# Attention over eight batches: the last heads of one batch run beside the first heads of the next, and the value products share the score buffers

## The chip, the core and the metric

The kernel runs on one core of one Trainium2 chip. The metric is the device time of one execution in microseconds (us). Engines are named as in the profile: PE is TensorE's matrix multiplication and PEld its weight loads, DVE is VectorE, ACT is ScalarE, POOL is GpSimd, SP is the queue that issues the DMAs. Each engine runs its own instruction stream and waits on semaphores for the others.

## The reference, cut to what matters

```python
def _L0_attn_ref(x, w_qkv, w_o):                    # x: (8, 544, 192), 12 heads of 64
    qkv = jnp.einsum('bpv,havn->bhapn', x, w_qkv)
    q, k, v = (qkv[:, :, 0], qkv[:, :, 1], qkv[:, :, 2])
    scores = jnp.einsum('bhqn,bhkn->bhqk', q, k) / scale
    attn = jax.nn.softmax(scores, axis=-1)
    out = jnp.einsum('bhqk,bhkn->bhqn', attn, v)
    out = out.transpose(0, 2, 1, 3).reshape(b, p, h * n)
    return jnp.einsum('bpi,ij->bpj', out, w_o)
...
    h = _L0_tok_ref(x, L0_tok_freq_bands, L0_tok_W)
    h = jnp.concatenate([h, txt], axis=1)
    h = h + _L0_attn_ref(_layernorm(h, axis=-1), L0_attn_w_qkv, L0_attn_w_o)
    h = h + _L0_ffn_ref(_layernorm(h, axis=-1), ...)
```

There are three phases, one after another, each over all eight batches: the token embedding, the attention and a soft mixture of experts. Only the attention is touched by the change.

## The kernel before, in words

`attn_phase` works batch by batch in a hardware loop (`Fori(0, NB)`), on 544 rows in five tiles (four of 128 and one of 32) and on twelve heads in six pairs. The work of a batch is cut into steps:

- TR: the normalised rows are transposed, in two parts. PE writes a score buffer, ACT and DVE copy it out as a high and a low part.
- QK(p, m): queries (m = 0) or keys (m = 1) of head pair p, ten matmuls into a score buffer. ACT copies the high part, DVE the low part, and SP then moves the pieces by DMA into the stacked operands `q_s`, `q_z` and `k_s` (function `stack`, L491: six DMAs after the queries, four after the keys).
- V(t): the values of row tile t for all heads, ten matmuls. Before the change they go to the two halves of the output buffer `at_o` for even t, and to the two transpose banks `at_bank` for odd t (`v_halves`, L454). Each half is copied out by ACT (high) and then DVE (low).
- S(n, i): the scores of head n for row tile i, four matmuls into a score buffer. DVE takes the maximum over the row, ACT the exponential with the sum.
- T(n, i): transposes of the exponentials through one of two banks, copied out by ACT (high) and DVE (low).
- PV(n, t): transposed exponentials times values, four matmuls per tile, all five tiles summed in `at_o`. ACT copies the sum out.
- Y(n): the projection of head n, ten matmuls, in a score buffer and a bank. DVE, ACT and POOL add it to the rows `h`.

There are two score buffers (`at_slot0` and `at_slot1`), and the users take them in turn, in the order of PE's steps: every second user gets the same buffer, and it has to wait until the user two before it has been copied out (`wait_slot_free`, L458). Banks are shared out in the same way.

The order of the steps is written out by hand in `ATTN_STAGES` (L313), one string per engine for even stages and one for odd stages. Stage n holds S of head n (one of S0 to S4 at a time), T and the first PV of head n-1 (`P0 P1`), the later PV and Y of head n-2 (`p2 p3 p4`, `Y`), one QK for the next pair (`Q`) and extra steps (`E`, from `extra_steps`): the V steps in stage 0, the layer norm of the next batch in stages 6 to 8, its TR in stage 10 and its QK(0, 0) and QK(0, 1) in stage 11. A batch has fourteen stages, 0 to 13: stage 0 has no T, PV and Y, stage 1 has only the T and first PV of head 0, and stages 12 and 13 hold only the T, PV and Y of heads 10 and 11. The loop branch stands at the end of stage 13. The first batch's TR and QK(0, m) run ahead of the loop (`PRO`, L365); in the last batch TR and QK(0, m) are made once more for a batch that doesn't come (`following = (b + 1) % NB`, L636).

S(n, 0) of an even head waits on PE for the stacked operands of its pair: `stacked[par].wait(pe, b, stack_count(n // 2))` (L774).

Of the kernel before, what the change touches and what calls it, by code (L numbers as in the profile page):

```python
# [20 lines left out]
ALU = mybir.AluOpType  # L21
# [26 lines left out]
class Tally:  # L48
# [252 lines left out]
def take_wait(eng, taken):  # L301
# [21 lines left out]
def attn_order(engine):  # L323


    steps = []
    for n in range(NH + 2):
        for token in ATTN_STAGES[engine][n % 2].split():
            name, i = token[0], int(token[1:] or 0)
            head = n - {"T": 1, "P": 1, "p": 2, "Y": 2}.get(name, 0)  # L330
            if name == "E":
                steps += extra_steps(n, i)
            elif name == "Q":
                if n // 2 + 1 < NP:
                    steps.append(("QK", n // 2 + 1, n % 2))
            elif 0 <= head < NH:
                steps.append(("Y", head) if name == "Y" else ("PV" if name in "pP" else name, head, i))
    return steps


def extra_steps(n, i):
# [3 lines left out]
    if n == 0:  # L345
        return [("V", i)]
    if n in (6, 7, 8):
        return [(("LS", "LM", "LA")[n - 6], i)]
    if n == 10 and i in (2, 3):
        return [("TR", i - 2)]  # L350
    if n == 11 and i in (2, 3):
        return [("QK", 0, i - 2)]
    return []


def attn_phase(nc, sem, h, aps):
# [5 lines left out]
    slot_of = {s: i for i, s in enumerate(x for x in steps if x[0] in ("TR", "QK", "S", "Y"))}  # L362
    bank_of = {s: i for i, s in enumerate(x for x in steps if x[0] in ("T", "Y"))}
    slot_users = list(slot_of)
    PRO = [("TR", 0), ("TR", 1), ("QK", 0, 0), ("QK", 0, 1)]  # L365
    qk_index = {s: i for i, s in enumerate(x for x in steps if x[0] == "QK")}
    NSLOT, NBANK = len(slot_of), len(bank_of)
    with ExitStack() as ctx:
# [43 lines left out]
        v_full = Tally(sem("at_v_full"), NTILE)  # L412
# [13 lines left out]
        pro_full = sem("at_pro_full")  # L426
        block = ctx.enter_context(nc.Block())

        def stack_count(p):

            return (p + 1) // 2 * STACK

        def pair_before(p):
            return (p - 1) % NP

        def full_wait(eng, it, step):
            if ahead(it):
# [13 lines left out]
        def slot_view(k, tq, width):  # L451
            return slots[k % 2][0:tq, :, 0:width]

        def v_halves(t):  # L454

            return [o_ps[:, a, :] for a in range(2)] if t % 2 == 0 else [banks[a][:, :] for a in range(2)]

        def wait_slot_free(eng, b, k):  # L458

            for back in range(1, NSLOT + 1):  # L460
                if (k - back) % NSLOT % 2 == k % 2:
                    break
            unit = slot_users[(k - back) % NSLOT]
            kind = unit[0]
# [927 lines left out]
```

## Time and profile before

| | us |
|---|---|
| median of 3 runs | 2632.05 |
| lowest and highest of the runs | 2631.26, 2632.74 |
| the profiled execution | 2633.86 |
| span of its trace | 2632.1 |
| attention, first S to last Y on PE | 611.73 to 1895.15 |
| PE busy, share of the span | 94% |

The trace's times count from the start of the span. PE is the busiest engine, but its share is a mean over the phases. What the attention waits for is read from the rows of one batch and of the turn from one batch to the next.

### The profile page before, as it was taken

What the parts mean: (1) busy time and instruction counts of PE and PEld (TensorE: products, weight loads), DVE (VectorE), ACT (ScalarE), POOL (GpSimd) and SP (SyncE); (2) the same over time, 40 slices, a digit from 0 to 9 for tenths busy, and PEclk for the clock granted to TensorE, in tenths of its full rate; (3) what the DMA queues carried; (4) which work ended last, traced back from release to release, by engine and by line L of the source; (5) the groups of instructions that cost most, each with busy time, mean ns of one, the idle gap of its engine ahead of it and who ended that gap; (6) DMA issues with size and microseconds to landing.
All of it is one profiled execution on the core that took longest, in us unless ns stands there. A gap on an engine that the chain in (4) does not pass through costs nothing. (4 is left out here: it accounts for less than half of the span.)

```text
span 2632.1 us, 50631 instructions
## 1 busy us (share of the span) xinstructions
PE 2463.6 (94%) x16424; PEld 2228.4 (85%) x16424; DVE 1775.5 (67%) x3345; ACT 1479.1 (56%) x3125; POOL 238.1 (9%) x371
## 2 busy tenths in 40 slices
PE   8999999977989999899999989999789999999999
PEld 8999999976878878788887878878668988898888
DVE  8988888855767767577676767767664355435543
ACT  4444444425767767677676767767564354435442
POOL 0000000000111111111111110111210011001000
PEclk9999999998999999999999999999989999999999
DMA  3000000012212222121221212122310000000000
GB/s 120 20 20 20 16 20 20 8 54 65 57 44 56 53 52 65 44 64 45 57 52 44 65 44 65 44 57 60 96 47 7 6 0 6 6 6 0 6 6 6
DMA packets 52332, 100.43 MB, mean 38 GB/s; under 512 B 9264, under 2 KB 13872, under 8 KB 50864
## 3 DMA queue, kind: packets, MB, share of 16 engines
q1 hardware_dynamic: 52144, 98.11, 14.4%
q8 instruction: 95, 1.56, 0.3%
q14 instruction: 93, 0.76, 0.1%
HBM read 26.49 MB, written 3.34 MB: 11 GB/s over the span
## 5 line engine op out<-in xcount | busy, mean ns | idle before, releaser
L228 PE MATMUL tok_acc<-tok_w,tok_feat 128*128 128x192 f32 x3456 | 565.5, 327 | 10.5 <-ACT tok_feat L183 10.5
L228 PEld LDWEIGHTS tok_acc<-tok_w,tok_feat 128*128 128x128 f32 x3456 | 564.0, 191 | 11.7 <-issue 10.5
L673 DVE TENSOR_REDUCE at_negmax<-at_slot 128x1 f32<-128x544 f32 (+1 forms) x480 | 341.8, 712 | 149.4 <-PE at_slot L781 148.2
L680 DVE TENSOR_TENSOR at_pt_l<-at_bank,at_pt_h 128x512 fp32r<-128x512 f32 (+3 forms) x672 | 364.0, 554 | 77.4 <-ACT at_pt_h L585 67.0
L578 ACT ACTIVATE at_prob<-at_slot,at_negmax 128x544 f32<-128x544 f32 (+1 forms) x480 | 341.5, 711 | 129.8 <-DVE at_negmax L673 128.7
L585 ACT ACTIVATE at_pt_h<-at_bank 128x512 fp32r<-128x512 f32 (+3 forms) x672 | 317.8, 488 | 116.0 <-PE at_bank L802 98.5
L802 PE MATMUL at_bank<-at_ident,at_prob 128*128 128x128 f32 (+1 forms) x1920 | 294.0, 275 | 31.4 <-DVE at_pt_l L680 29.0
L802 PEld LDWEIGHTS at_bank<-at_ident,at_prob 128*128 128x128 f32 (+1 forms) x1920 | 205.1, 131 | 71.4 <-issue 62.8
L541 POOL TENSOR_TENSOR h<-at_scaled,h 128x192 f32 (+1 forms) x288 | 162.7, 593 | 1132.9 <-ACT at_scaled L605 1132.9
L779 PE MATMUL at_slot<-at_k_s,at_q_s 128*128 128x272 f32 (+1 forms) x960 | 225.6, 317 | 22.5 <-issue 16.4
L183 ACT ACTIVATE tok_feat<-tok_turn 128x1024 f32<-128x1024 f32 x96 | 101.6, 1058 | 233.4 <-PE tok_acc L228 215.2
L814 PE MATMUL at_o<-at_pt_h,at_v_s 128*128 128x272 f32 x960 | 211.2, 301 | 0.0
L156 DVE SCALAR_TENSOR_TENSOR tok_turn<-tok_x,tok_freq,tok_whole 128x512 f32<-128x512 f32 x240 | 169.7, 748 | 46.4 <-ACT tok_feat L186 25.4
L781 PE MATMUL at_slot<-at_k_l,at_q_z 128*128 128x272 f32 (+1 forms) x960 | 199.5, 289 | 0.0
L814 PE MATMUL at_o<-at_pt_l,at_v_s 128*128 128x272 f32 x960 | 198.6, 288 | 0.0
L779 PEld LDWEIGHTS at_slot<-at_k_s,at_q_s 128*128 128x128 f32 (+1 forms) x960 | 133.9, 174 | 64.7 <-issue 37.1
L828 PE MATMUL at_slot<-at_wo,at_o_s 128*128 128x192 f32 x768 | 142.9, 329 | 11.1 <-ACT at_o_s L589 6.4
L814 PEld LDWEIGHTS at_o<-at_pt_h,at_v_s 128*128 128x128 f32 x960 | 148.6, 189 | 1.9
L814 PEld LDWEIGHTS at_o<-at_pt_l,at_v_s 128*128 128x128 f32 x960 | 150.3, 188 | 0.0
L781 PEld LDWEIGHTS at_slot<-at_k_l,at_q_z 128*128 128x128 f32 (+1 forms) x960 | 142.4, 174 | 3.0
L828 PEld LDWEIGHTS at_slot<-at_wo,at_o_s 128*128 128x128 f32 x768 | 122.5, 190 | 16.4 <-issue 8.0
L1208 DVE TENSOR_TENSOR ff_y<-ff_slot,ff_b 128x192 f32<-128x192 f32 x64 | 19.9, 353 | 172.3 <-PE ff_slot L1317 172.3
(181 smaller groups left out, 4300.7 us busy)
## 6 DMA issues: line engine op xcount, KB each, us to landing
at_k_s<-at_qk_h SPq DMA_DIRECT2D x196, 136.0 KB, 2.4
at_q_s<-at_qk_h SPq DMA_DIRECT2D x98, 136.0 KB, 2.3
at_q_s<-at_q_l SPq DMA_DIRECT2D x98, 136.0 KB, 2.4
at_q_z<-at_qk_h SPq DMA_DIRECT2D x98, 136.0 KB, 2.4
tok_x<-in_x_dram SPq DMA_DIRECT2D x40, 256.0 KB, 2.7
tok_w<-in_w_tok_dram SPq DMA_DIRECT2D x4, 1152.0 KB, 9.7
out_dram<-h SPq DMA_DIRECT2D x8, 384.0 KB, 2.7
at_prob<-in_w_qkv_dram SPq DMA_DIRECT2D x2, 1152.0 KB, 6.6
```

Of the source, the lines that this page charges most:

```text
L156: dve.scalar_tensor_tensor(turn[:, s, jj, :], x[:, c, :], freq[:, j:j + 1], whole[:, jj, :], ALU.mult, ALU.subtract).then_inc(turn_ok.sem, 1)
L228: last = pe.matmul(acc[t][:, 0:D], feat[:, s, kind, jj, t * P:(t + 1) * P], w[:, k, :], start=(k == 0), stop=(k == NKU - 1))
L541: pool.tensor_tensor(row, scaled[0:TQ[t], n % 2, t - 2, :], row, ALU.add).then_inc(pool_added.sem, 1)
L578: act.activation(prob[0:tq, n % 2, i, :].rearrange("p (a n) -> p a n", a=2), slot_view(slot_of[step], tq, HALF), ACT.Exp, bias=negmax[0:tq ...
L585: last = act.activation(dst, src, ACT.Copy)
L673: dve.tensor_reduce(negmax[0:tq, n, i:i + 1], slot_view(slot_of[step], tq, HALF), AXXY, ALU.max, negate=True).then_inc(max_ok.sem, 1)
L680: last = dve.tensor_tensor(dst, src, high.bitcast(F32), ALU.subtract)
L779: pe.matmul(slot[0:tq, a, 0:HALF], q_s[:, par, e, q], k_s[:, par, e, k], start=True, stop=False)
L781: last = pe.matmul(slot[0:tq, a, 0:HALF], q_z[:, par, e, q], k_l[:, par, k], start=False, stop=True)
L802: last = pe.transpose(bank[0:kw, t * P:(t + 1) * P], prob[:, n % 2, t, (i - 1) * P:(i - 1) * P + kw], ident[:, :])
L814: last = pe.matmul(o_ps[:, a, 0:HALF], v_s[:, t, n, :], pt[:, t, a * HALF:(a + 1) * HALF], start=(t == 0 and pt is pt_h), stop=(t == NTILE ...
L828: last = pe.matmul(dst, o_s[:, rows], wo[:, n, :], start=True, stop=True)
```

## The change

Fourteen stages of a batch become twelve. Stages 0 and 1 of a batch now hold also the T, PV and Y of heads 10 and 11 of the batch before (in the code, a step's `turn` is 1 where it is of the batch that follows). The loop body therefore begins at stage 2 and ends with stages 0 and 1 of the next batch, runs seven times, and is followed by stages 2 to 11 of the last batch and the remaining steps of heads 10 and 11, written out once more without a loop. Ahead of the loop stand TR, QK(0, m), and stages 0 and 1 of the first batch. The TR, QK(0, m) and layer norm for a batch after the last are gone.

The V steps move from stage 0 to stage 1 and from `at_o` and `at_bank` to the score buffers, one between each two S steps; a dummy user `D` (`("N",)`) takes a turn of the score buffers ahead of S1 without any work. Stages 2 to 11 keep their order.

```diff
 ATTN_STAGES = {
     "tensor": (
         "S0 p2 p3 E0 p4 S1 T0 T1 S2 T2 E1 Q T3 E2 S3 P0 T4 Y E3 S4 T5 E4 P1",
+        "S0 p2 p3 p4 E0 Q D S1 T0 E1 T1 S2 T2 E2 S3 T3 E3 T4 S4 E4 Y T5 P0 P1",
...
 def attn_order(engine):
     steps = []
-    for n in range(NH + 2):
-        for token in ATTN_STAGES[engine][n % 2].split():
+    for n in [*range(2, NH), 0, 1]:
+        following = 1 if n < 2 else 0
+        for token in ATTN_STAGES[engine][n if n < 2 else 2 + n % 2].split():
             name, i = token[0], int(token[1:] or 0)
             head = n - {"T": 1, "P": 1, "p": 2, "Y": 2}.get(name, 0)
+            turn = following - (head < 0)
+            head %= NH
...
-    if n == 0:
-        return [("V", i)]
+    if n == 1:
+        return [(1, ("V", i))]
...
     if n == 11 and i in (2, 3):
-        return [("QK", 0, i - 2)]
+        return [(1, ("QK", 0, i - 2))]
...
-            with sp.Fori(0, NB) as b:
-                for p in [*range(1, NP), 0]:
+            stack(-1, 1)
+            with sp.Fori(0, NB - 1) as b:
+                for p in (2, 3, 4, 5, 0, 1):
                     stack(b, p)
+            for p in range(2, NP):
+                stack(NB - 1, p)
...
                     elif kind == "V":
                         t = step[1]
-                        v_full.wait(act, b, t + 1)
+                        slot_wait(act, it, step)
+                        src = slot(step)[0:TQ[t], :, 0:6 * HD].rearrange("p a (h n) -> p a h n", n=HD)
...
                     elif kind == "V":
                         t = step[1]
-                        if t == 0:
-                            tr_l.wait(pe, b, 0)
-                            o_out.wait(pe, b, 0)
-                        elif t == 1:
-                            ptr_l.wait(pe, b, 0)
-                            scaled_ok.wait(pe, b, 0)
-                        else:
-                            v_l.wait(pe, b, t - 1)
+                        tr_l.wait(pe, it, 2)
...
-                                last = pe.matmul(v_halves(t)[a][0:TQ[t], 0:6 * HD], lhs[:, rows], rhs[:, cols],
+                                last = pe.matmul(out[0:TQ[t], a, 0:6 * HD], lhs[:, rows], rhs[:, cols],
...
                         if i == 0 and e == 0:
-                            stacked[par].wait(pe, b, stack_count(n // 2))
-                            proj_l.wait(pe, b, n)
+                            stacked_wait(pe, it, step, n // 2)
+                            done_wait(pe, it, step, proj_l, proj_low_at, ("QK", n // 2, 1))
...
-            with pe.Fori(0, NB) as b:
+            run(steps[pro:], -1, 1)
+            with pe.Fori(0, NB - 1) as b:
                 run(steps, b)
+            run(steps, NB - 1, 0)
```

The ACT, DVE and POOL loops change in the same way as PE's.

The first place is the end of stage 11 on PE. Before, the last matmuls of QK(0, 1) (`at_w1l`) are followed by PV steps of head 10 (`at_pt_h` and `at_pt_l`), the rest of which belong to stage 12:

```order
L766 MATMUL at_slot1<-at_x1s,at_w1l 128x272 x2
L814 MATMUL at_o<-at_pt_h,at_v_s 128x272 [waits at_ptr_l]
L814 MATMUL at_o<-at_pt_h,at_v_s 128x272
L814 MATMUL at_o<-at_pt_l,at_v_s 128x272 x2
L814 MATMUL at_o<-at_pt_h,at_v_s 128x272 [waits at_ptr_l]
```

After, one PV step stands between QK(0, 1) and the first scores of the next batch (`at_k_s,at_q_s`, line 856 of the changed file), which wait for the low part of the keys and for the stacked operands of pair 0:

```order
L843 MATMUL at_slot1<-at_x1s,at_w1l 128x272 x2
L890 MATMUL at_o<-at_pt_h,at_v_s 128x272 [waits at_ptr_l]
L890 MATMUL at_o<-at_pt_h,at_v_s 128x272
L890 MATMUL at_o<-at_pt_l,at_v_s 128x272 x2
L63 REGISTER_ALU
L63 REGISTER_ALU [waits at_exp_ok]
L856 MATMUL at_slot0<-at_k_s,at_q_s 128x272 [waits at_proj_l,at_stacked0]
L856 MATMUL at_slot0<-at_k_s,at_q_s 128x272
L858 MATMUL at_slot0<-at_k_l,at_q_z 128x272 x2
L890 MATMUL at_o<-at_pt_h,at_v_s 128x272 [waits at_ptr_l]
```

S(0, 0) of the next batch has moved in behind the first PV step, ahead of the other three.

The second place is the V steps on PE (`at_w0h,at_x0h` with 384 columns begin one). Before, in stage 0, V(2) goes to `at_o` and V(3) to the banks, with S(0, 3) between them:

```order
L755 MATMUL at_o<-at_w0h,at_x0h 128x384 [waits at_v_l]
L755 MATMUL at_o<-at_w0h,at_x0h 128x384
L755 MATMUL at_o<-at_w0h,at_x0l 128x384 x2
L755 MATMUL at_o<-at_w0l,at_x0h 128x384 x2
L755 MATMUL at_o<-at_w1h,at_x1s 128x384 x2
L755 MATMUL at_o<-at_w1l,at_x1s 128x384 x2
L62 REGISTER_ALU
L779 MATMUL at_slot0<-at_k_s,at_q_s 128x272 [waits at_exp_ok]
L779 MATMUL at_slot0<-at_k_s,at_q_s 128x272
L781 MATMUL at_slot0<-at_k_l,at_q_z 128x272 x2
L62 REGISTER_ALU
L755 MATMUL at_bank0<-at_w0h,at_x0h 128x384 [waits at_v_l]
```

After, in stage 1, the rows from the end of V(1) to the start of V(2), and `at_slot0` again for both:

```order
L832 MATMUL at_slot0<-at_w1l,at_x1s 128x384 x2
L875 MATMUL at_bank0<-at_ident,at_prob 128x128 [waits at_ptr_l,at_exp_ok]
L875 MATMUL at_bank0<-at_ident,at_prob 128x128 x3
L63 REGISTER_ALU
L856 MATMUL at_slot1<-at_k_s,at_q_s 128x272 [waits at_exp_ok]
L856 MATMUL at_slot1<-at_k_s,at_q_s 128x272
L858 MATMUL at_slot1<-at_k_l,at_q_z 128x272 x2
L63 REGISTER_ALU
L875 MATMUL at_bank1<-at_ident,at_prob 128x128 [waits at_ptr_l,at_exp_ok]
L875 MATMUL at_bank1<-at_ident,at_prob 128x128 x3
L63 REGISTER_ALU
L832 MATMUL at_slot0<-at_w0h,at_x0h 128x384 [waits at_tr_l,at_v_l]
```

All five V steps take `at_slot0` and S(1, 1) to S(1, 4) take `at_slot1`: each waits for the copies of the one before it. QK(1, 1) and S(1, 1) stand one after the other in `at_slot1`.

## Rows read from the trace of the kernel before

**Rows 1.** The page: busy time, share of the span, instructions of each engine.

```profile
PE 2463.6 (94%) x16424; PEld 2228.4 (85%) x16424; DVE 1775.5 (67%) x3345; ACT 1479.1 (56%) x3125; POOL 238.1 (9%) x371
```

**Rows 2.** Stretches: window, length, busy us (instructions) by engine, granted clock, DMA.

```profile
611.73:636.75 25.02, 23.50 (x144) 21.30 (x144) 15.44 (x29) 14.95 (x37) 0.00 (x0) 0.90 0.24 57
636.75:731.31 94.56, 91.34 (x683) 80.38 (x681) 72.64 (x149) 71.49 (x177) 14.22 (x25) 1.00 0.26 60
731.31:758.16 26.85, 24.97 (x182) 21.39 (x181) 18.50 (x34) 19.98 (x49) 4.20 (x8) 1.00 0.13 31
758.16:773.72 15.56, 11.42 (x79) 9.20 (x78) 6.11 (x13) 6.78 (x16) 3.36 (x6) 1.00 0.19 42
773.72:798.04 24.32, 22.81 (x143) 20.60 (x144) 15.44 (x29) 16.23 (x38) 0.00 (x0) 0.93 0.26 60
919.44:934.69 15.25, 11.42 (x79) 9.19 (x78) 6.11 (x13) 6.78 (x16) 3.34 (x6) 1.00 0.19 43
934.69:957.55 22.86, 21.34 (x144) 19.15 (x144) 15.45 (x29) 16.12 (x38) 0.03 (x1) 1.00 0.27 63
```

**Rows 3.** Waits of PE: who waits for whom, us in total, times, longest.

```profile
PE at_slot L779 <- issue: 16.4, 7, 2.5
```

**Rows 4.** PE in order of time: start, length, instruction, idle before and releaser.

```profile
757.66 0.41 PE L814 MATMUL at_o<-at_pt_h,at_v_s 128*128 128x272 f32 x2
758.16 0.41 PE L814 MATMUL at_o<-at_pt_h,at_v_s 128*128 128x272 f32 x2
...
773.72 0.81 PE L779 MATMUL at_slot<-at_k_s,at_q_s 128*128 128x272 f32 x2 [2.46 <-issue]
...
934.69 0.51 PE L779 MATMUL at_slot<-at_k_s,at_q_s 128*128 128x272 f32 x2 [2.15 <-issue]
...
1736.41 0.82 PE L779 MATMUL at_slot<-at_k_s,at_q_s 128*128 128x272 f32 x2 [2.41 <-issue]
...
1760.65 0.49 PE L779 MATMUL at_slot<-at_k_s,at_q_s 128*128 128x272 f32 x2
```

**Rows 5.** ACT, DVE and SP in order of time, after QK(0, 1) of stage 11.

```profile
757.86 0.63 ACT L572 ACTIVATE at_qk_h<-at_slot 128x544 fp32r<-128x544 f32 x1
...
758.51 0.73 DVE L666 SCALAR_TENSOR_TENSOR at_k_l<-at_slot,at_qk_h 128x544 fp32r<-128x544 f32 x1 [0.61 <-ACT at_qk_h L572]
...
758.51 2.51 SPq L504 DMA_DIRECT2D at_k_s<-at_qk_h  x4
```

**Rows 6.** ACT, SP and PE in order of time, ahead of the first batch.

```profile
606.19 0.62 ACT L572 ACTIVATE at_qk_h<-at_slot 128x544 fp32r<-128x544 f32 x1 [3.48 <-PE at_slot L766]
606.84 1.28 ACT L578 ACT_TABLE_LOAD   x1
...
607.34 2.51 SPq L504 DMA_DIRECT2D at_k_s<-at_qk_h  x4
...
611.73 0.82 PE L779 MATMUL at_slot<-at_k_s,at_q_s 128*128 128x272 f32 x2 [5.57 <-DMA at_k_s<-at_qk_h]
```

**Rows 7.** One V step on PE, ACT and DVE, and PE's next step.

```profile
778.57 0.51 PE L755 MATMUL at_bank<-at_w0h,at_x0h 128*128 128x384 f32 x2
...
779.97 0.52 PE L755 MATMUL at_bank<-at_w1l,at_x1s 128*128 128x384 f32 x2
780.32 0.41 PE L766 MATMUL at_slot<-at_x0h,at_w0h 128*128 128x272 f32 x2
...
780.52 0.87 ACT L564 ACTIVATE at_v_s<-at_bank 128x384 fp32r<-128x384 f32 x2 [0.69 <-PE at_bank L755]
...
781.43 1.02 DVE L659 TENSOR_TENSOR at_v_s<-at_bank,at_v_s 128x384 fp32r<-128x384 f32 x2 [0.88 <-ACT at_v_s L564]
```

**Rows 8.** Groups by line and shape, 600 to 1895 us: count, busy us, mean ns, idle before.

```profile
L673 DVE TENSOR_REDUCE at_negmax<-at_slot 128x1 f32<-128x544 f32 x384 | 274.0, 714 | 136.6 <-PE at_slot L781 135.6
...
L578 ACT ACTIVATE at_prob<-at_slot,at_negmax 128x544 f32<-128x544 f32 x384 | 274.3, 714 | 113.4 <-DVE at_negmax L673 112.3
L585 ACT ACTIVATE at_pt_h<-at_bank 128x512 fp32r<-128x512 f32 x384 | 228.7, 596 | 61.6 <-PE at_bank L802 56.6
```

More of the change, by code:

```diff
@@ L449, in transposed, with slot_view @@
             return [(dst[0:kw, i - 1, 0:NX], bank[0:kw, :])]
[L451 to L464, printed above, removed]
+        def slot_view(step, tq, width):
+            return slot(step)[0:tq, :, 0:width]
@@ new lines, in user_before, with wait_slot_free @@
+        def user_before(users, k, only):
+            for back in range(2, k + 1, 2):
+                unit = users[k - back]
+                if unit[0] != "N" and (only is None or turn_of[unit] == only):
+                    return unit, False
+            if only == 1:
+                return None, False
+            return next(x for x in users[len(users) - 2 + k % 2::-2] if x[0] != "N"), True
+        def wait_slot_free(eng, it, step, only):
+            unit, earlier = user_before(slot_users, slot_at[step], only)
+            if unit is None:
+                return
@@ new lines, in wait_slot_free, with wait_bank_free @@
+                "QK": lambda: (proj_l, proj_low_at[unit] + 1),
+                "S": lambda: (exp_ok, exp_at[unit] + 1),
+                "Y": lambda: (added, added_at[unit] + 1),
+            }[unit[0]]()
+            if unit[0] == "Y":
+                scaled_ok.wait(eng, it, 2 * unit[1] + 1 - (scaled_ok.per if earlier else 0))
+            tally.wait(eng, it, count - (tally.per if earlier else 0))
+        def wait_bank_free(eng, it, step, only):
+            unit, earlier = user_before(bank_users, bank_of[step], only)
+            if unit is None:
+                return
@@ L478, in wait_bank_free, with first_products @@
             if unit[0] == "T":
[L479 removed]
+                ptr_l.wait(eng, it, low_at[unit] + 1 - (ptr_l.per if earlier else 0))
             else:
[L481 removed]
+                scaled_ok.wait(eng, it, 2 * unit[1] + 2 - (scaled_ok.per if earlier else 0))
+        def first_products(order):
+            return [step for _, step in order].index(("QK", 0, 0))
@@ L533, in _ @@
                         ln.scale(pool, b)
[L534 to L542 removed]
+                    add(b, n)
@@ L544, in _, with run @@
+            for n in range(NH):
+                add(NB - 1, n)
         @block.scalar
         def _(act):
-            for s in (v_h, exp_ok, ptr_h, o_out, scaled_ok):
-                s.start(act)
-            tr_h.start(act, 2)
-            proj_h.start(act, 2)
             act.wait_ge(ident_ok, 5)
-            def run(order, b):
-                for step in order:
+            def run(order, it, only=None):
+                (_, tr_n), (_, v_n), (_, proj_n), (_, exp_n), (_, high_n), (_, o_n) = (
+                    amounts(act_steps, t, only) for t in (tr_at, v_at, proj_at, exp_at, high_at, o_out_at))
+                for turn, step in order:
@@ L627, in _, with run @@
             ln.start(dve, True)
-            tr_l.start(dve, 2)
-            proj_l.start(dve, 2)
             dve.wait_ge(ident_ok, 5)
-            def run(order, b):
-                for step in order:
+            def run(order, it, only=None):
+                (_, tr_n), (_, v_n), (_, proj_n), (_, max_n), (_, low_n), (_, rinv_n) = (
+                    amounts(dve_steps, t, only) for t in (tr_low_at, v_low_at, proj_low_at, max_at, low_at, rinv_at))
+                for turn, step in order:
@@ L634, in run @@
                     kind = step[0]
-                    if kind in ("LS", "LM", "LA"):
-                        following = (b + 1) % NB
-                        if kind == "LS":
-                            ln.sums(dve, following, step[1])
-                        elif kind == "LM":
-                            ln.moments(dve, b, step[1])
-                        else:
-                            ln.apply(dve, b, following, step[1])
-                    if kind == "TR":
+                    if only is not None and turn != only:
+                        continue
```

337 lines of the change are left out of this document (192 added, 145 removed), and 17 rows, old and new, of the table ATTN_STAGES.

## The prediction

> **What bounds the kernel now.** The page's first part comes first: PE is busy for 94% of the span, DVE and ACT far less [rows 1]. The reader should see that PE sets the pace nearly everywhere, so only what PE waits for can be won, and only what PE is made to wait for can be lost. The second view is the table of stretches, cut at the stages of the first two batches [rows 2]. Eight full stages, 2 to 9, take 94.56 us, 11.82 each, of which PE is not busy for 3.22, 0.40 each: little is left there, and the change leaves them alone. Stages 10 and 11 with TR and QK(0, m) take 26.85. The turn from batch to batch is the rest: stages 12 and 13 with the loop branch 15.56, then stages 0 and 1 24.32, together 39.88; at the next turn 15.25 and 22.86, together 38.11. The two differ mostly by 24.32 against 22.86, 1.46 us, with a granted clock of 0.93 in the one and 1.00 in the other: PE came back from its idle time at the lower level, 1.2 GHz, in the first case (score matmuls 0.81 against 0.51 us for the same pair) and at 2.4 GHz in the second [rows 4]. From the first S of stage 2 in the first batch, 636.75, to that of the last, 1760.65, seven periods pass, 160.56 each; less 94.56 + 26.85 = 121.41 the mean turn is 39.15, seven of them 274.0 [rows 2, 4].
>
> The third view is PE's waits: after each of the seven back branches PE stands still for 16.4 / 7 = 2.34 us with nothing to wait for but its own instructions ("issue") [rows 3]. The last view is the order in time on four engines around QK(0, 1) and around one V step; its rows give the price of the new waits.
>
> **The change part by part.** I take the new turn as: wait at S(0, 0), stage 0, stage 1, branch.
>
> *The wait at S(0, 0).* It needs the key DMAs of pair 0, which SP issues after ACT's copy of QK(0, 1). At the end of stage 11 that copy starts at 757.86 and SP's four DMAs at 758.51 [rows 5]; PE has finished issuing PV(10, 1) at 758.16, when PV(10, 2) starts [rows 4]. Before the first batch the same four DMAs start at 607.34 and S(0, 0), which waits for the last, at 611.73, 4.39 later [rows 6]. So S(0, 0) can start at 758.51 + 4.39 = 762.90, and PE waits 762.90 - 758.16 = 4.74 us. Before, stages 12 and 13 covered this; now PV(10, 2) to PV(10, 4) and T(11, i) are queued behind the waiting S(0, 0) and can't fill it, and ACT and DVE, whose next step is the same S, stand still too. Bounds: 2.86, if the last DMA had landed when SP is done with issuing (758.51 + 2.51 [rows 5]), and 5.57, the whole wait of the first batch [rows 6].
>
> *Stage 0* is then a full even stage: 11.82.
>
> *Stage 1* is a full stage with five V steps. V to the next step takes PE 780.32 - 778.57 = 1.75 [rows 7], so at PE's own pace the stage takes 11.82 + 5 x 1.75 = 20.57, or 20.17 without the 0.40 of waits. Into that come three waits. First, S(1, 1) follows QK(1, 1) at once and in the same buffer: copy and low part take from 757.86 to 758.51 + 0.73 = 759.24, 1.38 [rows 5], with handovers 1.5, and PE has nothing between. Second, V(1) to V(4) share one buffer. From the start of a V to the end of its last matmul 779.97 + 0.52 - 778.57 = 1.92, copy and low part until 781.43 + 1.02 = 782.45, so 3.88 in all [rows 7], and with the handover to PE, estimated like those between the engines there, 3.94. PE's work from one V to the next is V, one S and one or two T, 2.65 to 3.05 with S and T at about the 0.50 of a PV step [rows 4] or a little less. Three times the difference is 3 x 3.94 - (3.05 + 2.65 + 2.65) = 3.5; I add 0.4, since before V(2)'s copy ACT has the exponential of S(1, 2), 0.71, and a T copy, 0.60, to do [rows 8], part of which comes too late: 3.9. Third, Y(11) needs the buffer of S(1, 4), whose maximum and exponential (0.71 each [rows 8]) stand behind V(3)'s low part: 0.3. The stage is 20.17 + 1.5 + 3.9 + 0.3 = 25.9. Bounds: 20.6, all copies hidden, and 28.2, an exponential or a T copy ahead of each V copy.
>
> On V's buffers the Trainium skill speaks against the change: its "Perfetto Trace Analysis", section "Matmuls", says that independent matmul groups should rotate through different PSUM banks so that copying one out overlaps the next. The rotation before, `at_o` and `at_bank`, is lost for V. By the rule with rotation kept, stage 1 would be at PE's pace; without it, at that of the copies; the order puts all five V in one buffer, so it asks for the second.
>
> *The branch* stays at the end of stage 1: 2.34 per turn [rows 3], six times rather than seven, since the last batch is written out behind the loop. Entering the loop costs nothing: ACT's copy ahead of it ends at 606.81 and the first instruction inside begins at 606.84 [rows 6]; ACT's 1.28 us table load now stands there once, and was hidden anyway. For the branch the Trainium skill has a far lower price: "Advanced Engine Details and Errata", section "Control Flow Timing", gives about 108 ns for compare-and-branch, an estimate of 0.65 us for six. The 2.34 us of this trace decides.
>
> *The clock.* PE came back at the lower level at four of seven turns, the first at 773.72 and the last at 1736.41, after some 2.4 us of idle time [rows 4]; the wait of 4.74 is longer, so I take it at each of seven turns, and after half of the branches: 10.5 x 1.46 = 15.3. Bounds: none, and both at every turn, 14 x 1.46 = 20.4.
>
> So a turn is 4.74 + 11.82 + 25.9 + 2.34 = 44.80; seven less one branch 311.3; with the clock 326.6; against 274.0, **+52.6**.
>
> *Before the first batch*, stages 0 and 1 took 25.02 [rows 2]. Now stage 0 has five S and a QK in two buffers and little else. Each buffer is free after matmuls (1.1 at the lower clock), maximum and exponential (0.71 each), about 2.6 later; three rounds for S with a QK of 2.5 between make 10.6. Stage 1 comes to 25.9, a few of its V at the lower clock add 3, PV and Y of a batch before aren't there but are covered by the V waits in part: 39.5, **+14.5**, with bounds of +6 and +20.
>
> *The last batch* loses TR, QK(0, m) and layer norm for a batch that doesn't come. Stages 10 and 11 took 26.85; a stage without QK (ten matmuls at the pace of PV's four in 0.50, 1.3 us) takes 10.5, two 21.0: **-5.8**. Its last steps are those of stages 12 and 13 as before. Fewer register operations and the other instructions of the written-out batch I cost at nothing, since waits hide the sequencer; POOL's additions move with Y and nobody waits for them.
>
> Sum: 52.6 + 14.5 - 5.8 = +61.3. On the span of 2632.1 this is 2693.4; the profiled execution took 2633.86, 1.8 above the median of 2632.05, and the same gain or loss on the median gives **2693 us**, 2.3% slower.
>
> **The rivals.**
>
> *The overlap works (faster).* Place: the turn. PE waits neither at S(0, 0) nor in stage 1, so a turn is 11.82 + 20.57 + 2.34 = 34.73 against 39.15: seven less a branch 240.8, -33.2; start +6.2, end -5.8: 2599. It decides if all waits and clock losses of a turn stay under 4.42 less (14.5 - 5.8 - 2.34) / 7 = 0.9, so 3.5 us. For it: the underfilled stages 12, 13, 0 and 1 are real, PE is busy there for 34.2 of 39.88 [rows 2]. Against it: the DMA wait alone is 4.74.
>
> *V is hidden.* The wait at S(0, 0) stands, but ACT and DVE keep up and stage 1 runs at 20.57. Eight times -5.3 gives 2651. For it: ACT and DVE have room in the stage; against it: the chain through one buffer is longer than the PE work between two V.
>
> *The branch hurts on three engines.* DVE and ACT branch after T(0, 5), late in stage 1, each for some 2.3 us; if S(2, 0) then waits for both, and the clock stays low through parts of stage 1, a turn costs about 3 more: 2693 + 7 x 3 = 2714. For it: all streams branch at the same step. Against it: PE has PV(0, 0), PV(0, 1) and its own branch meanwhile.
>
> *Nothing is moved.* The order shows each step moved, so no more than a coincidence of sums gives 2632.
>
> **How the numbers follow.** The forecast, 2675 to 2706, has 0.58; V hidden (2651) 0.17; the branch (2714) 0.15; faster (2599) 0.06; no change 0.04. A change of 0.2%, 5 us, is about what can be told from none here. Faster by more: 0.06; within: 0.04; slower: 0.90. The range reaches from just below the second case, 2648, to the third, 2715; the bounds of stage 1 and the clock, about 15 each way around 2693, lie inside.
>
> **What would show it.** Right: PE idle 4 to 5 us before S(0, 0) with the DMA of `at_k_s` as releaser, seven times, and behind it matmuls of a pair at 0.8 rather than 0.5 us; V steps in `at_slot` some 4 us apart with DVE's `at_v_s` as releaser; about 1.5 before S(1, 1); six "issue" waits of 2.3; a period near 168 instead of 160.6. Wrong: a period below 161; S(0, 0) starting within 1 us of PV(10, 1); V steps 3 us apart; branches that cost PE over 4 us, or nothing.

## The result, and the profile after

The changed kernel takes 2700.42 us, the median of four runs (2696.65 to 2705.95), against 2632.39 of the kernel before in the same session (2631.26 to 2633.03). The ratio is 1.026, with a 95% interval of 1.0247 to 1.0273. The forecast was 2693. The profiled execution took 2705.95, the slowest of the four, so its rows add up to a loss some 4 us larger than the 68 us between the medians.

The page's line of busy times, same columns as [rows 1]:

```profile
PE 2488.9 (92%) x16394; PEld 2249.7 (83%) x16394; DVE 1770.4 (65%) x3321; ACT 1467.0 (54%) x3114; POOL 236.8 (9%) x369
```

PE runs 30 instructions fewer and is busy 25 us longer: the same matmuls took longer, which is the lower clock. The other engines did slightly less. The rest of the loss is idle time of PE, and the waits name it (waiting engine, tile, line, releaser; us in total, times, longest):

```profile
PE at_slot L856 <- DMA at_k_s<-at_qk_h: 36.0, 8, 5.5
PE at_slot L832 <- DVE at_v_s L743: 19.3, 20, 1.1
PE at_slot L856 <- issue: 14.0, 6, 2.5
PE at_slot L856 <- DVE at_k_l L750: 11.8, 8, 1.5
```

L856 is S, L832 is V. The third row answers to [rows 3]: six branches of 2.33 us on average. The other three are the waits that the forecast named: S(0, 0) on the key transfers, in seven turns and ahead of the first batch; V on the V before, at 20 of 24 places; S(1, 1) on the copy of QK(1, 1) in all eight batches. They are next to be seen in order of time, on PE through the first turn (start, length, instruction, idle before and releaser):

```profile
775.03 0.82 PE L856 MATMUL at_slot<-at_k_s,at_q_s 128*128 128x272 f32 x2 [4.37 <-DMA at_k_s<-at_qk_h]
...
789.27 0.41 PE L856 MATMUL at_slot<-at_k_s,at_q_s 128*128 128x272 f32 x2
...
791.27 0.51 PE L832 MATMUL at_slot<-at_w0h,at_x0h 128*128 128x384 f32 x2
...
795.91 0.52 PE L856 MATMUL at_slot<-at_k_s,at_q_s 128*128 128x272 f32 x2 [1.47 <-DVE at_k_l L750]
...
797.55 0.84 PE L832 MATMUL at_slot<-at_w0h,at_x0l 128*128 128x384 f32 x2
...
802.32 0.62 PE L832 MATMUL at_slot<-at_w0h,at_x0h 128*128 128x384 f32 x2 [0.35 <-DVE at_v_s L743]
...
806.70 0.61 PE L832 MATMUL at_slot<-at_w0h,at_x0h 128*128 128x384 f32 x2 [1.11 <-DVE at_v_s L743]
...
810.73 0.53 PE L832 MATMUL at_slot<-at_w0h,at_x0h 128*32 128x384 f32 x2 [1.07 <-DVE at_v_s L743]
...
818.82 0.51 PE L856 MATMUL at_slot<-at_k_s,at_q_s 128*128 128x272 f32 x2 [2.48 <-issue]
...
988.23 0.61 PE L856 MATMUL at_slot<-at_k_s,at_q_s 128*128 128x272 f32 x2 [2.13 <-issue]
```

775.03 is S(0, 0) and 789.27 is S(1, 0), so stage 0 took 14.24. The rows at 791.27, 802.32, 806.70 and 810.73 begin V(0), V(2), V(3) and V(4). The row at 797.55 is inside V(1): its pair lasts 0.84, where V(0)'s lasts 0.51. 818.82 and 988.23 are S(2, 0) behind the branch in the first and second turn. The lower clock shows in the lengths alone: a pair of 0.8 instead of 0.5.

The transfers behind the first wait, on ACT and on SP, answer to [rows 5]:

```profile
770.20 0.63 ACT L650 ACTIVATE at_qk_h<-at_slot 128x544 fp32r<-128x544 f32 x1
```

```profile
770.85 2.39 SPq L572 DMA_DIRECT2D at_k_s<-at_qk_h  x4
```

S(0, 0) starts 4.18 after SP began to issue; the forecast had taken 4.39 from the first batch.

The stretches (window, length, busy us and instructions by engine, granted clock, DMA), to be read beside [rows 2]. They are stage 0, stage 1 with the branch, stage 2, then a whole period of the changed kernel:

```profile
775.03:789.27 14.24, 13.74 (x86) 12.30 (x87) 7.66 (x15) 7.87 (x20) 1.01 (x2) 0.82 0.17 41
789.27:818.82 29.55, 22.89 (x137) 19.51 (x136) 14.27 (x28) 14.24 (x35) 2.37 (x5) 0.94 0.13 30
818.82:830.75 11.93, 11.42 (x86) 10.08 (x87) 7.65 (x15) 7.81 (x20) 0.89 (x2) 1.00 0.21 51
...
1115.77:1286.80 171.03, 154.78 (x1080) 135.18 (x1080) 112.90 (x224) 113.05 (x276) 21.80 (x38) 0.96 0.21 50
```

A period of the kernel before, from S(0, 0) to S(0, 0):

```profile
1094.46:1255.67 161.21, 150.61 (x1081) 131.64 (x1081) 112.69 (x224) 114.48 (x277) 21.77 (x38) 0.99 0.23 54
```

The two periods hold the same work (1080 and 1081 matmuls). The changed one is 9.82 longer: 4.17 of it is PE being busy longer, 0.96 against 0.99 of granted clock, and 5.65 is more idle time, 16.25 against 10.60. Over seven periods the mean difference is 9.0.

### The profile page after: what moved, and what is told of

The parts are those of the page before. It is cut to its first block and busy times, and to the rows that moved or that the text cites. A ratio compares the mean times of both kernels' runs of the same rounds, so it can differ in the third digit from the quotient of the medians.

```text
span 2704.2 us, 49892 instructions
## 1 busy us (share of the span) xinstructions
PE 2488.9 (92%) x16394; PEld 2249.7 (83%) x16394; DVE 1770.4 (65%) x3321; ACT 1467.0 (54%) x3114; POOL 236.8 (9%) x369
## 5 line engine op out<-in xcount | busy, mean ns | idle before, releaser
L856 PE MATMUL at_slot<-at_k_s,at_q_s 128*128 128x272 f32 (+1 forms) x960 | 231.6, 323 | 67.8 <-DMA at_k_s<-at_qk_h 36.0
L611 POOL TENSOR_TENSOR h<-at_scaled,h 128x192 f32 (+3 forms) x288 | 162.8, 593 | 1206.5 <-ACT at_scaled L683 1094.6
L875 PEld LDWEIGHTS at_bank<-at_ident,at_prob 128*128 128x128 f32 (+1 forms) x1920 | 210.7, 133 | 57.1 <-issue 47.5
L856 PEld LDWEIGHTS at_slot<-at_k_s,at_q_s 128*128 128x128 f32 (+1 forms) x960 | 136.3, 179 | 113.2 <-issue 35.1
L890 PE MATMUL at_o<-at_pt_l,at_v_s 128*128 128x272 f32 x960 | 205.4, 296 | 0.0
L890 PEld LDWEIGHTS at_o<-at_pt_h,at_v_s 128*128 128x128 f32 x960 | 156.1, 198 | 3.3 <-issue 1.8
L890 PEld LDWEIGHTS at_o<-at_pt_l,at_v_s 128*128 128x128 f32 x960 | 157.1, 197 | 0.0
L904 PE MATMUL at_slot<-at_wo,at_o_s 128*128 128x192 f32 x768 | 142.9, 329 | 5.7 <-DVE at_x0l L732 3.6
L1194 ACT ACTIVATE ff_hid<-ff_slot,ff_b 128x256 f32<-128x256 f32 x192 | 73.6, 482 | 110.8 <-PE ff_slot L1320 110.8
```

Source lines behind the costliest of these rows:

```text
L611: pool.tensor_tensor(row, scaled[0:TQ[t], n % 2, t - 2, :], row, ALU.add).then_inc(pool_added.sem, 1)
L856: pe.matmul(out[0:tq, a, 0:HALF], q_s[:, par, e, q], k_s[:, par, e, k], start=True, stop=False)
L875: last = pe.transpose(bank[0:kw, t * P:(t + 1) * P], prob[:, n % 2, t, (i - 1) * P:(i - 1) * P + kw], ident[:, :])
L890: last = pe.matmul(o_ps[:, a, 0:HALF], v_s[:, t, n, :], pt[:, t, a * HALF:(a + 1) * HALF], start=(t == 0 and pt is pt_h), stop=(t == NTILE ...
```

## The experiments

Each experiment starts from the changed kernel unless it says otherwise. Stage lengths are differences between the S(n, 0) rows of its trace.

**The keys one stage earlier.**

```diff
-    if n == 10 and i in (2, 3):
+    if n == 9 and i in (2, 3):
         return [(1, ("TR", i - 2))]
-    if n == 11 and i in (2, 3):
+    if n == 10 and i in (2, 3):
         return [(1, ("QK", 0, i - 2))]
```

> The transposes of the next batch move from stage 10 to stage 9, and QK(0,0) and QK(0,1) from stage 11 to stage 10, on the three engines alike; nothing else moves. Theory (each batch starts late because its first scores stand two PV pairs behind the product whose copy and four transfers they need, and PE's clock falls in that gap): seven waits of 4.37 us go, 30.6, and with them the lower clock at the head of stage 0, which took 14.24 instead of 11.82, 7 x 2.4 = 16.9; 2700 - 47 = about 2653, from 2640 with more of the lower clock gone to 2665 with none; S(0,0) then shows no transfer as its releaser and its pair matmuls last 0.5. Rival (the chain has no slack anywhere, the work only waits two stages earlier): a wait of some 4 us shows ahead of the transposes or of S(10,0), and the time stays at 2690 to 2705.

Measured: 2665.48 (2664.83 to 2666.09), 35 less than the changed kernel, 41 between the two profiled executions. The waits of its PE:

```profile
PE at_slot L856 <- DMA at_k_s<-at_qk_h: 7.6, 1, 7.6
PE at_slot L856 <- ACT at_prob L656: 8.9, 11, 2.2
```

The transfers release PE once only, ahead of the first batch. Stage 0 takes 11.80 to 11.83 in every turn instead of 13.2 to 14.6, so the wait and the clock behind it were one loss, as the theory has it. Of the 47 expected from the rows, 41 came in the rows. What is missing there is 0.9 us per turn in stages 9 to 11 (40.4, against 39.5 without the wait) and a longer wait before the first batch; the rest of the distance to 2653 is that the sum took the profiled execution's rows off the median of 2700.

**Three PV steps ahead of the first scores.**

```diff
-        "S0 p2 p3 E0 p4 S1 ...
+        "p2 p3 p4 S0 E0 S1 ...      (stage 0, TensorE)
```

> In stage 0 of TensorE's order PV(10,2) to PV(10,4), which stood behind S(0,0), go ahead of it. Six matmul pairs of 0.25 us then stand in the gap. Theory (a hole of a fixed end, which any free work fills): the wait falls from 4.37 to 2.9 us, 7 x 1.5 = -10, to 2690; where the shorter idle keeps the clock up in some turns, as it did in three of six waits of 2.4 us at the loop's end, up to 7 x 2.4 more, to 2673. Taken: 2686. Rival (the hole is not bounded by the transfers, but moves with the work): the wait stays at 4.4 us and the time at 2700; or the PV steps wait themselves, for the low parts of the last transposes, and it is slower, 2705.

Measured: 2685.49 (2684.74 to 2687.49). The first scores of the first turn:

```profile
775.29 0.52 PE L856 MATMUL at_slot<-at_k_s,at_q_s 128*128 128x272 f32 x2 [2.85 <-DMA at_k_s<-at_qk_h]
```

The wait is 4.37 - 1.51 = 2.86 as forecast, with the same end: the hole has a fixed end, and free work fills it. That is 7 x 1.5 = 10.6 of the 15 won (20 between the two profiled executions); the rest is less time at the lower clock. Not all of that stayed won: stage 0, without those three steps, took 11.6, 1.3 above 11.82 - 1.51 where 2.4 had been lost, but stage 2 now took 13.25 to 13.33 in all six turns behind a branch, where three had.

**V through both buffers by turns.**

```diff
-  S1 T0 E1 T1 S2 T2 E2 S3 T3 E3 T4 S4 E4 Y
+  S1 T0 S2 T1 E1 T2 E2 S3 T3 S4 T4 E3 E4 Y      (stage 1, TensorE; the others likewise)
```

> In stage 1 the order S V S V S V S V becomes S S V V S S V V on the three engines, so that V(1) to V(4) take both score buffers by turns and not one alone. Theory (each V waits for the low part of the V before, in its own buffer): of the 2.4 us of waits on that low part per stage about 2 go, eight times: -16, to 2684; the steps of V are no longer about 4 us apart. Rival (what sets the stage is the sum of ScalarE's and VectorE's links, not the buffer): new waits on exponentials take the place of the old, and the time stays within 5 us of 2700.

Measured: 2707.18 (2703.9 to 2708.58): nothing won, and perhaps a few microseconds lost (the runs of the two kernels overlap). The waits of PE:

```profile
PE at_slot L832 <- ACT at_prob L656: 9.0, 17, 1.1
PE at_slot L856 <- DVE at_v_s L743: 7.9, 8, 1.0
PE at_slot L904 <- DVE at_v_s L743: 2.4, 7, 0.4
```

V no longer waits for V. V now waits for the exponential of the S two users before it, and S and Y (L904) wait for V: 9.0 + 7.9 + 2.4 = 19.3, to the tenth what the one buffer cost. The rival's waits came, and the time missed its bound of 5 us by 2; its reason, that the work of ACT and DVE bounds the stage, is tested by another order below and falls there. The prediction had cited the Trainium skill ("Perfetto Trace Analysis", section "Matmuls") for rotating matmul groups through different PSUM banks. The run does not agree for this order: rotation alone gave nothing. As I read the rows, neighbours in a buffer still followed each other too closely; an experiment below bears on that.

**QK(1, 1) apart from S(1, 1).**

```diff
-  S0 p2 p3 p4 E0 Q D S1      (stage 1, TensorE)
+  S0 p2 E0 Q p3 p4 D S1
-  S0 p4 E0 Q T0 S1           (stage 1, ScalarE)
+  S0 E0 Q p4 T0 S1
```

> In stage 1 V(0) and QK(1,1) go ahead of PV(11,3) and PV(11,4), which leaves 1.0 us of matmuls between QK(1,1) and S(1,1), where there was nothing; on ScalarE the copies of V(0) and QK(1,1) go ahead of that of PV(11,4). Theory (S(1,1) waits 1.47 us for VectorE's copy of QK(1,1) out of the same buffer, and PE's clock falls in it, so that V(1) takes 3.2 instead of 2.1 us): -1.0 of wait and -1.2 of clock, eight times, -8 to -18; taken 2687. Rival (V(1) could not start earlier, its own buffer holds it): the wait shows at V(1) instead, and the time stays within 4 us of 2700.

Measured: 2694.63 (2693.47 to 2694.78), less than half of what was expected. The waits of PE:

```profile
PE at_slot L856 <- DVE at_k_l L750: 4.8, 8, 1.5
PE at_slot L832 <- DVE at_v_s L743: 22.6, 24, 1.1
```

The wait ahead of S(1, 1) fell from 1.47 to 0.47 in the turns, V(1) ran at the higher clock in all turns (2.02 us instead of up to 3.30), and stage 1 with the branch fell from 29.0 to 27.4. But V waits 3.3 more, and stage 2, at the lower clock in three of six turns before, took 13.4 in all six: 3 x 1.5 = 4.5 lost again. As I read it, the lower clock was put off to the next gap.

**TensorE's turns unrolled.**

```diff
-            with pe.Fori(0, NB - 1) as b:
+            for b in range(NB - 1):
                 run(steps, b)
```

> TensorE's own program holds the seven turns one behind the other instead of a loop over them; the other engines keep their loops, and no step changes its place. Theory (the 2.13 to 2.52 us ahead of S(2,0) in six places, in which TensorE waited for nothing, are its own branch back, and the 1.59 us at 648.0 its entry): 6 x 2.34 = 14.0 and 1.6 go, and with them the lower clock at the head of stage 2, which in three of the six turns took 13.4 instead of 11.9: 3 x 1.5 = 4.5; 2700 - 20 = about 2680, from 2676 to 2686. Rival (the stall is a matter of how instructions reach the engine, and straight code has it too, at other places, or more of it): idle time of TensorE that waits for nothing shows elsewhere, and the time stays at 2695 or above. Second rival (the clock falls wherever a gap follows the waits of stage 1): the gap goes, but V(1) and what follows it run at the lower clock in all turns, and only 14 to 16 come back, 2685.

Measured: 2687.53 (2684.75 to 2688.53), 13 won between the medians, not 20. Between the profiled executions, the slowest of the changed kernel and the fastest of this one, it is 21, so that the rows show more than the medians do. The six "issue" waits are gone; the 1.59 at 648.0 is still there (at 646.0), so it is not the entry to the loop. The rows of DVE and PE show what it is:

```profile
644.89 1.01 DVE L743 TENSOR_TENSOR at_v_s<-at_slot,at_v_s 32x384 fp32r<-32x384 f32 x2 [1.68 <-ACT at_v_s L643]
```

```profile
646.00 0.49 PE L890 MATMUL at_o<-at_pt_h,at_v_s 128*128 128x272 f32 x2 [1.59 <-issue]
```

PV(0, 0) needs the low part of V(4), which is done at 645.90; PV(0, 0) starts 0.10 later. In the changed kernel the same two are 647.92 and 648.02. In the later batches Y(11) stands there.

The time is near the second rival's, but V(1) does not run lower: stage 1 takes 25.6 in all turns but one, and V(1) 2.02 or 2.03. The 1.47 of wait ahead of S(1, 1) is there as before, so that wait does not bring the lower clock by itself. Stage 2 takes 13.3 to 14.5 in the six turns. DVE and PE at the head of it in the second turn:

```profile
981.54 1.35 DVE L757 TENSOR_REDUCE at_negmax<-at_slot 128x1 f32<-128x544 f32 x2 [2.57 <-PE at_slot L858]
```

```profile
978.48 0.42 PE L856 MATMUL at_slot<-at_k_s,at_q_s 128*128 128x272 f32 x2
978.73 0.41 PE L858 MATMUL at_slot<-at_k_l,at_q_z 128*128 128x272 f32 x2
...
983.16 0.52 PE L856 MATMUL at_slot<-at_k_s,at_q_s 128*128 128x272 f32 x2 [1.03 <-ACT at_prob L656]
```

S(2, 0) is complete at 979.14, but DVE takes its maximum only at 981.54, and S(2, 1)'s right behind it (the x2). DVE has a loop of its own, and its own branch: neither rival had named that, and two more runs bear on it.

**The kernel before with TensorE unrolled** (`pe.Fori(0, NB)` becomes `for b in range(NB)`, and the prologue's test asks for a negative batch).

> The kernel before, with TensorE's eight batches one behind the other instead of a loop over them; nothing else changes. Theory (the seven places of 2.3 to 2.5 us ahead of its V steps, 16.4 in all, in which TensorE waited for nothing, are the branch back, and no other wait stands behind them): -16, to about 2616, from 2612 to 2622. Rival (the first V of a batch waits there for something else that comes at the same time, the low part of the transposed input or a buffer, so that the wait only gets another name): 2628 to 2633.

Measured: 2634.07 (2631.68 to 2635.89), ratio 1.0005 (0.9996 to 1.0014): nothing. That is the rival's time, and what the rows show is another kind of renaming. At the first turn, ACT, DVE and PE:

```profile
774.06 1.28 ACT L578 ACT_TABLE_LOAD   x1 [2.38 <-issue]
```

```profile
773.97 1.35 DVE L673 TENSOR_REDUCE at_negmax<-at_slot 128x1 f32<-128x544 f32 x2 [2.57 <-issue]
```

```profile
776.21 0.52 PE L779 MATMUL at_slot<-at_k_s,at_q_s 128*128 128x272 f32 x2 [2.19 <-ACT at_prob L578]
```

ACT stands still for 2.38 and DVE for 2.57 at the end of their own loops, and ACT loads its table behind that. In the kernel before, PE's own pause had covered both. Without it S(0, 2) waits 2.19 for the exponential of S(0, 0): the same time under another name.

**Three engines unrolled** (the edit above, on `act.Fori` and `dve.Fori` too).

> The changed kernel with the turns of TensorE, ScalarE and VectorE unrolled, where only TensorE's were before; SyncE and GpSimd keep their loops, and no step changes its place. With TensorE alone unrolled stage 2 took 13.27 to 14.51 us in six turns and 11.74 to 11.83 where no turn ends ahead of it; in those six VectorE took the maxima of S(2,0) and S(2,1) back to back, 2.57 us after it was free and 2.4 after S(2,0) was there, and S(2,2) waited for an exponential. Theory (each engine pays for its own branch back, and TensorE's own had hidden the others' in the looped kernel): the pause of VectorE goes, stage 2 takes 11.8 to 11.9 in every turn, 82.4 - 71.4 = 11 in all, 2687.5 - 11 = about 2676, from 2672 to 2680. Rival (what lengthens stage 2 is the lower clock after the waits of stage 1): stage 2 stays at 13.3 or more and the time at 2684 to 2690.

Measured: 2671.38 (2669.03 to 2675.84), 16 less than with TensorE alone and just under the range expected. Stage 2 takes 11.73 to 11.75 in every batch. DVE's maximum of S(2, 0) in the first turn:

```profile
815.83 0.72 DVE L757 TENSOR_REDUCE at_negmax<-at_slot 128x1 f32<-128x544 f32 x1 [0.21 <-PE at_slot L858]
```

0.21 of idle time instead of 2.57: the theory holds, though the run takes out ACT's branch and DVE's at once and does not say which of the two set stage 2. Taking the branches out gives 29 us in all, twice the 14.0 that PE's waits show; the lower clock behind three of them, 4.5, is in it. Unrolling also takes out the register arithmetic of the loops (the REGISTER_ALU rows of the order listings), which no run separates from the branch; stage 9, far from any branch, became 0.4 shorter.

**Keys, QK and TensorE's loop together** (the first, fourth and fifth edit).

> Three edits at once: keys and transposes one stage earlier, V(0) and QK(1,1) ahead of PV(11,3) and PV(11,4) in stage 1, and TensorE's turns unrolled. Theory (three holes that stand apart and add up): 2665.5 from the first alone, less 5.8 as the second alone gave, less the 20 of the branch: about 2640, from 2636 to 2646, which is still above the 2632 of the kernel before, since the waits of V on its one buffer stay. Rival (they take from the same lower clock, so that the sum is less than its parts): 2648 to 2655.

Measured: 2644.56 (2643.66 to 2647.34), ratio 1.0044 (1.003 to 1.0058). The gains add up to within 2 us: 2700.4 - 34.9 - 5.8 - 12.9 = 2646.8.

**Stage 1 in another order, with the early keys.**

```diff
+ORDER of stage 1
+tensor "p2 S0 E0 Q p3 p4 S1 S2 T0 T1 E1 T2 E2 S3 D T3 T4 S4 E3 E4 T5 Y P0 P1"
+scalar "S0 E0 Q S1 p4 T0 S2 T1 E1 T2 E2 S3 T3 T4 S4 E3 E4 T5 Y"
+vector "S0 E0 Q S1 S2 T0 T1 E1 T2 S3 E2 S4 T3 T4 E3 E4 Y T5"
```

> The keys and transposes one stage earlier, as before, and stage 1 in an order of its own on the three engines: QK(1,1) well ahead of S(1,1); S(1,1) and S(1,2) together, then V(1) and V(2) together between transposes, then S(1,3) and S(1,4), then V(3) and V(4), and the free place of the buffers behind S(1,3), so that no V follows a V or a QK in its buffer without other work between. The loop stays. Theory (what is lost in stage 1 are waits for the buffers, and its order can hide nearly all of them): stage 1, 28.0 to 29.8 us with the branch with the early keys alone, comes near its own work and the branch, 20.2 + 2.4 = 22.6, say 23.5: -5.5 eight times, -44, to about 2621, from 2610 to 2640; that is below the 2632 of the kernel before. Rival (the links of ScalarE and VectorE bound the stage, as turning the buffers alone suggested): 2655 to 2665.

Measured: 2633.29 (2631.99 to 2634.6), ratio 1.0003 (0.9994 to 1.0012): as fast as the kernel before, the whole loss of the change recovered. Stage 1 with the branch takes 23.6 to 24.0; no wait on `at_v_s` is left among PE's waits. Here the same rotation does work, with other work between the neighbours in a buffer; the run moved QK(1, 1) and the V steps together, so it does not price the two apart. That the work of ACT and DVE bounds the stage, the rival here and in the rotation alone, is out: it would have been 2655 to 2665. The time is 12 us more than forecast. Stage 0 takes 12.33, as PV(11, 2) now stands in it, so that stages 0 and 1 together won 4.6 eight times, not 5.5; and stage 2 takes 13.4 in five of six turns, where three did before. Stage 2 in the first and the second turn:

```profile
804.16:816.08 11.92, 11.42 (x86) 10.07 (x86) 7.66 (x15) 7.80 (x20) 0.90 (x2) 1.00 0.21 51
962.53:975.98 13.45, 12.94 (x86) 11.60 (x87) 7.66 (x15) 7.86 (x20) 0.91 (x2) 0.87 0.18 45
```

Same work, a granted clock of 1.00 against 0.87, after branches of 2.65 and 2.38.

**The same, TensorE unrolled.**

> The same with TensorE's seven turns unrolled. Theory (the six stalls of 2.4 us are the branch's alone): 14 less than with the loop, and where the clock no longer falls at the head of stage 2 up to 6 x 1.5 = 9 more: about 2604, from 2598 to 2612. Rival (with the stalls gone TensorE reaches the lower clock a little later, as the unrolled turns showed with 13.3 to 14.5 us in stage 2): only 5 less than with the loop.

Measured: 2610.34 (2609.01 to 2610.51), 23 less. Stage 2 takes 12.0 to 12.5: the first theory, with a little of DVE's branch left.

**Stages 9 to 11 in other orders too.** The three engines follow the same plan; TensorE's strings:

```diff
+9  "p2 Q p3 S0 p4 T0 E0 S1 T1 S2 T2 E1 T3 S3 T4 E2 Y E3 T5 S4 P0 P1 E4"
+10 "p2 S0 p3 S1 p4 S2 T0 E0 E1 T1 E2 T2 E3 P0 T3 Y S3 Q T4 S4 T5 P1 E4"
+11 "E0 p2 S0 p3 p4 Q T0 E1 S1 T1 E2 S2 E3 T2 T3 S3 P0 T4 Y E4 T5 S4 P1"
```

> The same, and stages 9, 10 and 11 too in orders of their own, with the transposes and the first QK pairs spread between the scores. With the early keys these three stages took 40.4 us together; seven stages without such extra work take 11.7 each, and 2 transposes of 0.8 and 2 QK of 1.25 come on top, 39.1. Theory: -1.2 in seven turns, -8, to about 2596. Rival (nothing is left there, and new orders only bring new waits): no change, or up to 10 slower.

> The order of stages 1, 9, 10 and 11 that gave 2588, with TensorE's loop kept. Theory (the branch is paid as such, six times 2.4 to 2.9 as in the other kernels, and the clock at the head of stage 2 beside it): +14 to +17 and 6 x 1.1 of clock, to about 2610, as unrolling took 23 from the order of stage 1 alone. Then the batches that run into one another are some 22 faster than the kernel before with the loop on both sides. Rival (the denser turn hides the stall): 2590 to 2600.

Measured: 2588.15 (2587.18 to 2589.08) unrolled, ratio 0.9833 (0.9819 to 0.9846), and 2609.35 (2608.14 to 2610.24) with the loop, ratio 0.9911 (0.9898 to 0.9925). The gain of 22 was under-estimated at 8: stages 8 to 11 together went from 52.2 to 49.1 per turn. My floor for them had been wrong, since stages 10 and 11 have no QK of a next pair. Stage 0, stage 1 and a period of the faster one:

```profile
765.07:777.38 12.31, 11.82 (x91) 10.47 (x90) 8.93 (x18) 9.03 (x23) 2.33 (x5) 1.00 0.23 55
777.38:798.38 21.00, 20.22 (x133) 17.55 (x132) 14.01 (x27) 13.56 (x34) 0.72 (x2) 1.00 0.16 36
...
1071.07:1224.54 153.47, 148.07 (x1082) 129.77 (x1081) 112.83 (x225) 111.90 (x276) 21.77 (x39) 1.00 0.24 56
```

The period is 7.7 below that of the kernel before and 17.6 below the change as it was made, with the same work: PE idle for 5.40, granted clock 1.00. This version beats both kernels. With the loop on both sides the overlap, so ordered, is 23 us faster than the kernel before; as first ordered it cost 68. The orders of stages 9 to 11 might serve the kernel before too, which wasn't tried.

## Why the prediction was right, and where it was off

The direction, the place and the waits were right; the price of the lower clock, the parts of stage 1 and the last batch were mis-sized. In the profiled execution the loss is 72.1 on the span, and 68.0 between the medians, where the sum said 61.3. The prediction names its range twice, as 2675 to 2706 and as 2648 to 2715; 2700 lies in both.

| term | predicted | measured |
|---|---|---|
| wait at S(0, 0), per turn | 4.74 | 4.36 |
| stage 0 without the clock's loss | 11.82 | 11.8 (with the early keys) |
| stage 1 without branch, per turn | 25.9 | 26.6 |
| branch on PE, six times | 2.34 | 2.33 |
| clock, all turns | 15.3 | 17.0 in stage 0, 4.5 in stage 2, more in V(1) |
| seven turns | +52.6 | +63.2 |
| before the first batch | +14.5 | +12.4 |
| last batch | -5.8 | -3.4 |

The turns come from S(2, 0) of the first and the last batch in the changed kernel, on PE, against the same two of [rows 2, 4]:

```profile
649.10 0.42 PE L856 MATMUL at_slot<-at_k_s,at_q_s 128*128 128x272 f32 x2
...
1836.15 0.42 PE L856 MATMUL at_slot<-at_k_s,at_q_s 128*128 128x272 f32 x2
```

Seven periods in 1187.05, 169.58 each, against 160.56.

*The wait at S(0, 0).* Right to 0.4, seven times 4.35 to 4.37, and the early keys showed that it was the cause and not a symptom.

*The clock* was under-sized. I took 1.46 for a fall, from the whole-stage difference of [rows 2]; stage 0 took on average 14.25 instead of 11.82, so 2.43 each time. The bounds of 0 to 20.4 for all turns were passed: 17.0 in stage 0 and 4.5 in three stages 2 make 21.5, with V(1) still to come. I had let the price of a fall be a constant, and it is not one even for the same wait. With TensorE unrolled the waits at S(0, 0) were 4.39 to 4.41 and stage 0 took 13.17 to 13.43, a price of 1.4 to 1.6, near my 1.46; in the changed kernel it took 13.20 to 14.60 after 4.35 to 4.37. Stage 0 of the second turn, in the changed kernel and with TensorE unrolled:

```profile
944.88:959.45 14.57, 14.03 (x86) 12.58 (x87) 7.67 (x15) 7.87 (x20) 1.01 (x2) 0.79 0.17 40
```

```profile
939.41:952.84 13.43, 12.94 (x86) 11.58 (x87) 7.66 (x15) 7.86 (x20) 1.01 (x2) 0.87 0.18 42
```

Nor does the length of a branch say whether the clock falls behind it: in the changed kernel it fell in stage 2 after 2.13, 2.19 and 2.31 and held after 2.41, 2.48 and 2.52. What sets the price stays open.

*Stage 1* came out right to 0.7, by errors that cancel. The V waits were over-sized: 0.35 + 1.11 + 1.07 = 2.5 in the first turn instead of 3.9, and Y(11) waited 0.1. In their place V(1) ran at the lower clock in six of seven turns, which took it from 2.03 to between 2.88 and 3.30 and hid the wait of V(2) wholly or in part. PE's own pace was under-sized: in the turn in which V(1) ran at the higher clock, stage 1 took 25.81 without the branch, of which 1.47 and 2.83 are waits for buffers, so 21.5, not 20.17. The later order, without these waits, has the same 21.5 (21.0 and one PV step of 0.5). The first turn's V(2), V(3) and V(4) start 4.4 and 4.0 apart, near the 3.94 of the forecast. That the stage as a whole came so near is luck.

*The branch* was right as PE's trace shows it, and wrong as a price. The third rival, that the branch hurts on three engines, was priced at 2714 with the objection that PE's own branch gives the others time. In the looped kernel the objection holds: stage 2 took 11.92 or 11.93 where the clock held, against 11.74 without any branch. Without PE's branch the rival is what is left. For the estimate of 0.65 us that the prediction drew from the Trainium skill ("Advanced Engine Details and Errata", section "Control Flow Timing"), the trace disagrees: 14.0 in six branches on PE alone. The Trainium skill's "Runtime: NRT & Kernel Launch", section "Instruction fetch mechanics", has a taken branch stall where its target isn't at hand, and gives that as one reason why kernels prefer full unrolling. The runs agree as far as they go (2700 to 2671 with three engines unrolled); that the fetch is the reason no run here shows.

*The first batch* was nearly right. *The last* saved less: its stages 10 and 11 took 23.9 together, not 21.0. Without the TR and QK steps PE waited elsewhere, twice in stage 10 and once in stage 11, for a copy of transposes, for the addition to `h` and for an exponential; I had taken PE's pace alone.

```profile
1935.26 0.63 PE L875 MATMUL at_bank<-at_ident,at_prob 128*128 128x128 f32 x4 [1.03 <-DVE at_pt_l L764]
...
1940.19 0.41 PE L856 MATMUL at_slot<-at_k_s,at_q_s 128*32 128x272 f32 x2 [0.92 <-DVE h L778]
...
1948.21 0.52 PE L856 MATMUL at_slot<-at_k_s,at_q_s 128*128 128x272 f32 x2 [1.50 <-ACT at_prob L656]
```

*The rival "V is hidden"* was wrong for this order, but another order made it nearly true: 21.0 in stage 1, and 0.5 for the PV step that went ahead of it.

## What to carry to other kernels

Where loop turns are run into one another, what the old seam covered must be found again: here a copy and four transfers, which had stood beside the last heads' work, came to stand bare for 4.4 us a turn, and moving their source one stage ahead gave back half of the loss. An order through two shared buffers is judged by the distance between neighbours in one buffer, not by the rotation alone. A pause that one engine shows at a loop's end may cover the same pause on the others. Taking it from TensorE alone gave 0, 13, 23 and 21 us in four kernels here, so look first at what the other engines do in that time.

## What the runs showed of the hardware that I had not expected

- PE, ACT and DVE each pause at the end of their own loop, at nearly the same time: 2.0 to 2.9 us on PE in the looped kernels here, 2.1 to 2.4 on ACT and 2.2 to 2.6 on DVE in the kernel before with TensorE unrolled. Unrolling PE alone gave 0 in the kernel before and 13 in the changed one; unrolling three engines gave 29.
- A gap's price in clock isn't constant. After 4.35 to 4.37 us of idle time all seven stages 0 took 13.2 to 14.6 instead of 11.8, part of each at the lower level; after 4.39 to 4.41, with TensorE unrolled, 13.2 to 13.4. After a branch of 2.1 to 2.5 three of six stages 2 took 13.4 instead of 11.9, and five of six once stage 1 had been made denser, where the one that did not followed a branch of 2.65. So the length of the gap alone does not give the price. With one gap shortened or gone, the fall was found at the next one more often: stage 2 took 13.25 to 13.44 in all six turns once three PV steps went ahead of S(0, 0), and also once QK(1, 1) was set apart from S(1, 1).
